# Selective scan: the input term from scaled, transposed tiles made on three engines, in place of broadcast rows of B

**Trace summary.** The page is one execution under the profiler, slowest core; times in us unless marked ns, Lnnn a source line. Parts: engine busy times, 40 slices in busy tenths (PEclk is TensorE's granted clock), DMA queues, the critical chain, the costliest instruction groups (busy, mean ns, idle before and its releaser), DMA issues. The chain is left out here.

```text
span 1985.9 us, 48067 instructions
## 1 busy us (share of the span) xinstructions
PE 1802.7 (91%) x18622; PEld 959.6 (48%) x18622; DVE 1586.5 (80%) x3424; ACT 1176.8 (59%) x2365; POOL 593.2 (30%) x556
## 2 busy tenths in 40 slices
PE   6888888999799999999999978888888999999987
PEld 2444454444355555555444434444543555555544
DVE  7899966566789999896656568999668989999955
ACT  4676623222268888787422246766353888888855
POOL 3899931000200000004000027999531000000042
PEclk9899998999789999999999988999996999999999
DMA  5443300311312222222031113434013222232200
GB/s 161 121 129 127 128 11 0 83 52 37 105 31 51 51 51 51 51 39 42 1 81 51 40 41 115 134 124 131 11 29 96 49 55 55 55 55 55 33 23 22
DMA packets 68800, 127.94 MB, mean 64 GB/s; under 512 B 20343, under 2 KB 30852, under 8 KB 67164
## 3 DMA queue, kind: packets, MB, share of 16 engines
q1 hardware_dynamic: 68284, 124.34, 24.6%
q10 hardware_dynamic: 288, 0.52, 0.1%
HBM read 107.15 MB, written 16.48 MB: 62 GB/s over the span
## 5 line engine op out<-in xcount | busy, mean ns | idle before, releaser
L1791 ACT ACTIVATE a_probs<-a_ps_k 128x512 f32<-128x512 f32 (+3 forms) x1280 | 599.4, 544 | 218.1 <-PE a_ps_k L1690 136.7
L1672 PE MATMUL a_ps_q<-a_k_op,a_q_op 84*32 84x512 bf16 (+7 forms) x5120 | 536.4, 366 | 24.7 <-DMA a_k_op<-a_k_parts 9.2
L1855 DVE TENSOR_REDUCE a_maxes<-a_ps_q 128x1 f32<-128x512 f32 x768 | 504.6, 686 | 66.5 <-PE a_ps_q L1672 63.9
L1686 PE MATMUL a_ps_k<-a_q_op,a_k_op 87*32 87x512 bf16 (+7 forms) x5120 | 513.5, 351 | 3.3 <-ACT a_probs L1791 2.7
L1708 PE MATMUL a_ps_o<-a_probs,a_vh 128*32 128x512 f32 (+3 forms) x2752 | 316.4, 505 | 0.8 <-ACT a_probs L1791 0.8
L1672 PEld LDWEIGHTS a_ps_q<-a_k_op,a_q_op 72*32 72x32 bf16 (+1 forms) x5120 | 187.2, 97 | 171.4 <-DVE a_maxes L1855 69.0
L1852 DVE CUSTOM_DVE_ANT_0 a_ps_q<-a_ps_q,all_c_mask_q 128x128 f32<-128x128 f32 (+3 forms) x512 | 248.3, 496 | 5.7 <-PE a_ps_q L1672 4.7
L1686 PEld LDWEIGHTS a_ps_k<-a_q_op,a_k_op 75*32 75x32 bf16 (+1 forms) x5120 | 184.3, 96 | 129.7 <-ACT a_probs L1791 77.4
L1113 ACT ACTIVATE e_silu<-e_psg,all_me_b 128x512 f32<-128x512 f32 x128 | 87.8, 687 | 227.9 <-PE e_psg L1045 227.9
L1936 POOL CAST a_max_parts<-a_neg_max 128x16 bf16<-128x16 f32 x32 | 6.3, 197 | 706.4 <-DVE a_neg_max L1860 706.4
L1196 DVE SCALAR_TENSOR_TENSOR e_mid<-e_psv,all_me_b,e_silu 128x512 f32<-128x512 f32 x128 | 95.8, 750 | 126.7 <-PE e_psv L1047 122.7
(11 more groups left out here) (297 smaller groups left out, 2587.6 us busy)
## 6 DMA issues: line engine op xcount, KB each, us to landing
m0st_c_rows<-m_bc_rows SPq DMA_DIRECT2D x32, 512.0 KB
e_w_rows<-e_comb SPq DMA_DIRECT2D x64, 256.0 KB, 3.3
m1st_c_rows<-m_bc_rows SPq DMA_DIRECT2D x32, 512.0 KB
a_q_op<-a_q_parts SPq DMA_DIRECT2D x30, 288.0 KB
a_k_op<-a_k_parts SPq DMA_DIRECT2D x30, 288.0 KB
m0st_b_rows<-m_bc_rows SPq DMA_DIRECT2D x32, 256.0 KB
m1st_b_rows<-m_bc_rows SPq DMA_DIRECT2D x32, 256.0 KB
a_outputs<-a_o_sb SPq DMA_DIRECT2D x448, 18.0 KB
```

Of the source, the lines that this page charges most:

```text
L1672: last = pe.matmul(ps_q[32 * r:32 * r + 32, use % QB, 0:width], q_op[h % SLOT][0:NR, part(t, r)], k_op[h % SLOT][0:NR, kc * CH:kc * CH + w ...
L1686: last = pe.matmul(ps_k[32 * r:32 * r + 32, b % KB, 0:width], k_op[h % SLOT][:, part(j, r)], q_op[h % SLOT][:, c * CH + first:c * CH + fir ...
L1791: act.activation(probs[:, n % PSLOT, 0:width], ps_k[:, b % KB, 0:width], ACT.Exp).then_inc(exp_done, 1)
L1855: dve.tensor_reduce(found, bank, AX.X, ALU.max).then_inc(q_read, 1)
```

**Timings so far.**

- median of 3 runs: 1986.76 us
- span of the profiled execution: 1985.9 us
- scan loop of block 0, stretch 61 to 251 us: VectorE busy: 179.78 us of 190
- same stretch: GpSimd busy: 180.02 us
- same stretch: TensorE matmul busy: 161.92 us
- same stretch: ScalarE busy: 126.38 us
- same stretch: granted TensorE clock: 0.98

**Reference program.**

```python
x_dbl = u @ x_proj_w.T                     # u: [2048, 256]
dt, Bm, Cm = x_dbl[:, :8], x_dbl[:, 8:24], x_dbl[:, 24:40]
delta = softplus(dt @ dt_proj_w.T + dt_proj_b)
A = -exp(A_log)                            # [256, 16]
def step(h, inp):                          # over the 2048 tokens
    d_t, u_t, b_t, c_t = inp
    dA = exp(d_t[..., None] * A)
    h = dA * h + (d_t * u_t)[..., None] * b_t[:, None, :]
    y = einsum('bdn,bn->bd', h, c_t)
    return h, y
y = (scan(step) + u * D) * silu(z)
```

**Modification.** For each tile of 128 tokens, `du` of both halves is turned once, so that tokens lie on the partitions (`du_T`, 128x256 per tile). In each step the eight tiles of the stretch are multiplied by their B column, a scalar per partition: five on ScalarE, one on VectorE, two on GpSimd (in the first step six on VectorE, two on GpSimd). TensorE turns the scaled tiles back into the drive: eight 128x128 turns per half. The rows of B, the bf16 parts, the diagonals, VectorE's multiply, GpSimd's part product and ScalarE's copy are gone. The C reads get four buffers in place of two, TensorE's order in a step becomes turn, sum, turn, sum, and two of the four products `delta * u` move to GpSimd. Cut to its core:

```diff
+UNITS = SCT // P
+READS = 4
+UNITS_FIRST = ["dve"] * 6 + ["pool"] * 2
+UNITS_BY = ["act"] * 5 + ["dve"] + ["pool"] * 2
...
+            def place(q, h):
+                if q:
+                    pe.wait_ge(scanned, NH2 * (q - 1) + h + 1)
+                for j in range(UNITS):
+                    if h == 0:
+                        who = (UNITS_FIRST if q == 0 else UNITS_BY)[j]
+                        pe.wait_ge(unit_sem[who], units_made(who, q, j))
+                    last = pe.transpose(drive[:, h, tile(j)], units[q % 2][:, j, tile(h)], g["ident"][:, :])
+                last.then_inc(driven, 1)
...
             for q in range(STEPS):
...
+                if q + 1 < STEPS:
+                    place(q + 1, 0)
+                if q:
+                    sum_states(q - 1, 1)
+                if q + 1 < STEPS:
+                    place(q + 1, 1)
+                if q == 0:
+                    pe.wait_ge(du_copied, NC)
+                sum_states(q, 0)
+            sum_states(STEPS - 1, 1)
...
             for q in range(STEPS):
                 exps(q, 0)
...
+                ahead = units_by("act", q + 1) if q + 1 < STEPS else []
+                for j in ahead[:len(ahead) // 2]:
+                    unit(q + 1, j)
                 exps(q, 1)
                 carry_over(q - 1, 0)
+                for j in ahead[len(ahead) // 2:]:
+                    unit(q + 1, j)
                 carry_over(q - 1, 1)
...
+            def unit(q, j):
+                dve.wait_ge(du_copied, NB * (q // NS + 1))
+                if q >= 2:
+                    dve.wait_ge(driven, NH2 * (q - 1))
+                dve.tensor_scalar(units[q % 2][:, j, :], du_T[:, UNITS * (q // NS) + j, :], b_scale(q, j), None,
+                                  ALU.mult).then_inc(dve_units, 1)
...
-            make_drive(0)
...
+            for q in range(STEPS):
+                if q + 1 < STEPS:
+                    for j in units_by("dve", q + 1):
+                        unit(q + 1, j)
+                scan(q, 0)
...
+                scan(q, 1)
...
+                    pool.tensor_tensor(read[reading(q, h)][:, :], state[half(q, h)][:, :], c_rows[q % 2][:, :],
+                                       ALU.mult).then_inc(read_ready, 1)
+                    if h == 0 and q + 2 < STEPS:
+                        for j in units_by("pool", q + 2):
+                            unit(q + 2, j)
```

More of the change, by code:

```diff
@@ L216, in mamba, with mamba_state @@
             delta = mi.sb("delta", [P, NH2, TOK])
-            du = mi.sb("du", [P, NH2, TOK])
-            bc3 = mi.sb("bc3", [SPL * 2 * NS, TOK], BF16)
-            bc_dram = nc.dram_tensor(tag + "_bc_rows", (2 * NS, TOK), F32, kind="Internal").ap()
+            bc_dram = nc.dram_tensor(tag + "_c_rows", (NS, TOK), F32, kind="Internal").ap()
             neg_a = mi.sb("neg_a", [P, NH2, NS])
             diag_d = mi.sb("diag_d", [P, NH2, P])
-            du_T = mi.sb("du_T", [P, NSC, TPC, P])
-            b_cols = mi.sb("b_cols", [P, NSC, TPC, XDBL])
-            mamba_state(nc, g, w, tag + "st", x, xn, u, gate, delta, du, du_T, b_cols, bc3, bc_dram, neg_a, diag_d, normed, loads)
+            du_T = mi.sb("du_T", [P, NT, D_IN])
+            b_cols = mi.sb("b_cols", [P, NT, XDBL])
+            mamba_state(nc, g, w, tag + "st", x, xn, u, gate, delta, du_T, b_cols, bc_dram, neg_a, diag_d, normed, loads)
         finish(gate)
-def mamba_state(nc, g, w, tag, x, xn, u, gate, delta, du, du_T, b_cols, bc3, bc_dram, neg_a, diag_d, normed, loads):
+def mamba_state(nc, g, w, tag, x, xn, u, gate, delta, du_T, b_cols, bc_dram, neg_a, diag_d, normed, loads):
     with ExitStack() as ctx:
@@ L237, in mamba_state @@
             me = Memory(nc, early, tag + "in")
+            raw = me.sb("raw", [P, NH2, CONV - 1 + TOK])
             xT = me.sb("xT", [P, TOK])
-            raw = me.sb("raw", [P, NH2, CONV - 1 + TOK])
             xd = me.sb("xd", [P, TOK])
[L241 to L251, removed]
+        with ExitStack() as early:
+            du = Memory(nc, early, tag + "in").sb("du", [P, NH2, TOK])
+        later = [m.sb(f"later{s}", [P, SCT]) for s in range(4)]
+        m.sb("between", [P, NH2 * (CONV - 1)])
+        c_rows, read, decay = [m.sb("c_rows0", [P, SCT])], [m.sb(f"read{s}", [P, SCT]) for s in range(2)], []
+        decay += [m.sb(f"decay{s}", [P, SCT]) for s in range(3)]
+        state = [m.sb(f"state{s}", [P, SCT]) for s in range(2)]
+        c_rows.append(later[0])
+        read += later[1:3]
+        state.append(later[3])
+        units = [m.sb(f"units{s}", [P, UNITS, D_IN]) for s in range(2)]
         carry = m.sb("carry", [P, NH2, NS])
@@ L269, in mamba_state @@
         delta_ready = m.sem("delta_ready")
-        du_ready = m.sem("du_ready")
+        du_ready = [m.sem(f"du_ready{c}") for c in range(NC)]
         a_exp = m.sem("a_exp")
         chain = m.sem("chain")
[L273 to L277, removed]
         c_stored = [m.sem(f"c_stored{k}") for k in range(NSC)]
@@ L282, in mamba_state @@
         du_copied = m.sem("du_copied")
-        rows_spread = m.sem("rows_spread")
         c_loaded = [m.sem(f"c_loaded{s}") for s in range(2)]
-        b_loaded = [m.sem(f"b_loaded{s}") for s in range(2)]
         decay_ready = m.sem("decay_ready")
[L287 to L291, removed]
+        act_units = m.sem("act_units")
+        dve_units = m.sem("dve_units")
+        pool_units = m.sem("pool_units")
+        driven = m.sem("driven")
         scanned = m.sem("scanned")
@@ L299, in mamba_state @@
         STEPS = NSC * NS
-        MADE = SCT - CH
-        STACKED = 16 * SPL * NC // 2
         block = ctx.enter_context(nc.Block())
@@ L311, in mamba_state, with turned_du @@
         items += [("dt", c, h) for c in range(1, NC) for h in range(NH2)]
-        bank_of = [k % RING for k in range(TAIL)] + [0, 1, 6, 2, 3, 4, 5, 6, 7]
+        bank_of = [k % RING for k in range(TAIL)] + [0, 1, 2, 3, 4, 5, 0, 1, 2]
+        du_banks = [3, 6, 4, 6]
         reader = {"u": raw_copied, "xd": xd_ready, "dt": delta_ready, "gate": gate_ready}
-        def at_bank(b):
-            return acc[:, b, :] if b < RING else turned[:, b - RING, :]
         def bank(what, c, h=0):
-            return at_bank(bank_of[items.index((what, c, h))])
+            return acc[:, bank_of[items.index((what, c, h))], :]
+        def turned_du(c):
+            first = du_banks[c]
+            return acc[:, first:first + 2, :] if first < RING else turned[:, :, :]
         def reads(what, c, h):
@@ L329, in product_made @@
             return items.index((what, c, h)) + 1
-        def early_chunk(k):
-            return k * SCT // CH
         def time(q, first=0, last=SCT):
@@ L341, in half, with reading, b_scale, units_by @@
             return (NH2 * q + h) % 3
+        def reading(q, h):
+            return (NH2 * q + h) % READS
+        def b_scale(q, j):
+            return b_cols[:, UNITS * (q // NS) + j, RANK + q % NS:RANK + q % NS + 1]
+        def units_by(who, q):
+            return [j for j in range(UNITS) if (UNITS_FIRST if q == 0 else UNITS_BY)[j] == who]
+        def units_made(who, q, j):
+            return sum(len(units_by(who, p)) for p in range(q)) + units_by(who, q).index(j) + 1
+        unit_sem = {"act": act_units, "dve": dve_units, "pool": pool_units}
@@ L343, in _, with turn_b @@
         @block.tensor
         def _(pe):
-            def turn_b():
+            def turn_b(k):
                 pe.wait_ge(norm.copied, NC)
-                for k in range(NSC):
-                    pe.wait_ge(xd_ready, early_chunk(k) + 1)
+                for c in range(NB * k, NB * (k + 1)):
+                    pe.wait_ge(xd_ready, c + 1)
                     for j in range(TPC):
-                        at = (TPC * k + j) * XDBL
-                        last = pe.transpose(turned[:, 1, at:at + XDBL], xd[0:XDBL, tile(TPC * early_chunk(k) + j)], g["ident"][0:XDBL, 0:XDBL])
+                        at = (TPC * (c - NB * k) + j) * XDBL
+                        last = pe.transpose(turned[:, k, at:at + XDBL], xd[0:XDBL, tile(TPC * c + j)], g["ident"][0:XDBL, 0:XDBL])
@@ L352, in turn_b, with turn_du @@
                 last.then_inc(b_turned, 1)
-            def turn_du(k):
-                pe.wait_ge(du_ready, early_chunk(k) + 1)
-                pe.wait_ge(delta_ready, NH2 * (k + 1) + 1)
+            def turn_du(c):
+                pe.wait_ge(du_ready[c], 1)
+                if c == 0:
+                    pe.wait_ge(delta_ready, NH2 * 2)
+                elif c == 1:
+                    pe.wait_ge(b_copied, 2)
+                elif c == 2:
+                    pe.wait_ge(delta_ready, NH2 * 2 + 1)
+                    pe.wait_ge(du_copied, 1)
+                else:
+                    pe.wait_ge(du_copied, 2)
+                out = turned_du(c).rearrange("p b (j h d) -> p b j h d", h=NH2, d=P)
@@ L357, in turn_du @@
                 for j in range(TPC):
```

(237 more changed lines are left out.)

**Outcome.** The edit cost 1.2% of the run time.

The kernel after took 2011.29 us (median, 2008.67 to 2012.2), against 1987.89 us for the kernel before beside it: a ratio of 1.0115, with a 95% interval of 1.0094 to 1.0136. The change made the kernel slower by about 23 us; the forecast was 14 us faster, and 2011 us lies outside its range.

The account below looks back on a forecast made before the run. GpSimd was to bound the scan step at about 5.8 us: 0.1 us less in 31 steps, 3 us a block, plus about 4 us from start and end, over two blocks about 14 us, so 1973 us, range 1946 to 1999.

Parts of the forecast that it names:

- the price of a GpSimd tile: Scan loop, GpSimd: each of two 128x256 tiles about 0.4 us, 0.28 us by elements alone plus a fixed part.
- a dear GpSimd tile: Rival in the scan loop: GpSimd's tile takes 0.65 us, step 6.3 us, time about 2000 us; chance of slower 0.22.
- the forecast step of 5.8 us: Scan loop: GpSimd's reads 4.67 us, two tiles 0.8 us and 0.35 us lost to VectorE's tile; before 5.9 us.
- start and end: Outside the steady steps: about 4 us more gain a block, from reads without gaps and gating hidden behind GpSimd's backlog.
- the case in which the engines do not hold each other up: Scan loop: if the lock between VectorE and GpSimd does not bite, step 5.5 us and time near 1948 us.
- The price of the shared access for GpSimd: Scan loop: VectorE and GpSimd hold each other up, so VectorE's tile always costs full GpSimd 0.35 us a step.
- That VectorE could wait without setting the step: Scan loop: VectorE, at 4.9 us, can wait up to 0.9 us for GpSimd without setting the step.
- TensorE and ScalarE held, as forecast: Scan loop: beside 3.6 us of sums TensorE has 2.2 us for sixteen turns, 0.14 us each; ScalarE has room.

**Why the prediction was wrong.**

**The cause.** The change makes the kernel slower because GpSimd sets the step of the scan, and the two tiles that it was given cost it 1.86 us where the product that it gave up had cost 1.27 us. A step is two reads of 2.36 us each and those tiles: 6.49 us from one step to the next after (the records overlap a little), against 5.91 us before. With nothing altered but these two tiles, computed as x * b + 0.0 in place of x * b, a tile takes 0.50 us in place of 0.94 us, the step 5.61 us, and the kernel 1966.42 us in place of 2011.29 us. With the two tiles handed to ScalarE the kernel takes 1944.93 us.

**The step that failed: the price of a GpSimd tile.** I took 0.4 us a tile, from an instruction of the same kind on the same engine that scaled 768 elements in 0.83 us. It measured 0.94 us. The row was of another form: it multiplies and adds, while the tile only multiplies. When that very instruction was split into a multiplication and an addition, the two took 2.15 and 2.14 us; a tile with a multiplication and an addition of constants took 0.42 us, close to the 0.4 us assumed. I had named a dear GpSimd tile as the strongest way to a slower kernel, but put it at 0.65 us and the time at 2000 us; 0.94 us gave 2011 us. Two times (0.94 - 0.4) us is 1.1 us a step, and the forecast step of 5.8 us would have become 6.9 us by that; it was 6.49 us, because of the next point. Two of my other sums were loose: 0.4 us over 62 steps is 24.8 us, and start and end were to give 8 us, so the case of the dear tile comes to 2004 us, not 2000 us, and the case in which the engines do not hold each other up to 1954 us, not 1948 us.

**The price of the shared access for GpSimd was wrong too.** I expected VectorE's tile to wait for GpSimd, and in turn to cost GpSimd 0.35 us a step. The first half held: the tile took 2.07 us (median) beside a full GpSimd and 0.33 us (median) in the kernel that hands GpSimd's two tiles to ScalarE, where GpSimd was idle at the start of most of them. Beside the full GpSimd, the tile ended 0.15 us (median of 64) behind the end of the GpSimd instruction in which it had begun. This agrees with the Trainium skill, SBUF — State Buffer, section "Who interferes with whom", by which VectorE's scaling can take a second pair of ports that GpSimd also uses, and the later of the two stands still until the other is done. The second half did not hold: with VectorE's tile moved to ScalarE the step fell from 6.49 to 6.45 us only (means), so it cost GpSimd about 0.04 us. In one step of the kernel after, VectorE's tile ends at 160.82 us; reckoned back by the 0.33 us that it takes alone, which is an estimate, it begins to run at about 160.5 us, near the end of GpSimd's read (160.66 us). GpSimd's next instruction starts at 160.64 us, so only the last 0.2 us of the tile lie beside it.

**That VectorE could wait without setting the step was right.** Its tile filled VectorE to 139 of 140 us, but with that tile on ScalarE the kernel took 2004.81 us, 1.0094 of the kernel before, with an interval that overlaps that of the change (1.0115); VectorE then idled 1.10 + 0.64 us a step.

**TensorE and ScalarE held, as forecast.** I allowed each turn 0.14 us. With the two tiles moved from GpSimd to ScalarE, TensorE was busy for 140 of 140 us and the step was 5.2 us; less 3.44 us for four sums (eight instructions at 0.43 us apart), that is 0.11 us a turn. In the kernel after, ScalarE was busy for 95 of 140 us.

**Start and end gave more than forecast.** I had put them at about 4 us a block. 31 steps at 0.58 us more are 18.0 us a block, but the profiled blocks grew by 11.7 and 7.8 us, so start and end gave 6.3 and 10.2 us, and the loss came out smaller for it. GpSimd's first read came later (by 6.0 us in the first block; by 2.0 us in the second, counted from its first turn), but between the first read and the end of the last one GpSimd needed only 5.7 and 5.8 us more: before it had idled 12.0 us ahead of its reads, after it hardly idled at all. The two blocks make 19.5 of the 24.5 us between the profiled executions; 0.8 us more lie between the blocks and 4.3 us behind them, in stages that the change does not touch. Behind the second block TensorE was for longer at the lower of its two clock levels (1.2 GHz in place of 2.4): the granted clock averaged 0.95 against 0.97 in the kernel before, and TensorE was busy for 547.1 us in place of 541.2 us with the same work; whether that is the cause of the 4.3 us was not tried.

**What stays open** is why GpSimd's scaling with one operation is slower than with two; the runs show that it is, with a multiplication alone, with an addition alone, with a constant and with a column, but not what happens inside.

**What to carry to other kernels.**

Price an instruction by a row of its own form, with as many operations and the same kinds of operands, before it goes onto the engine that is full; the name of the operation is not enough, and here it was off by more than a factor of two. Where GpSimd scales by one factor, try it as a multiplication with an addition of zero. And an engine that stands in a long instruction may only be spending a wait there: take the instruction away before calling it the limit.

**What the runs showed of the hardware.**

- GpSimd's scaling of fp32 tiles with one operation took 0.60 us for 128 elements, 0.94 us for 256 (both with a column), and 2.15 us for 768 (with a constant); with a multiplication and an addition it took 0.50 us for 256 with a column, 0.42 us for 256 and 0.83 us for 768 with constants. At 256 and 768 elements the extra operation makes it quicker by a factor of 1.9 to 2.6.
- A scalar per partition in place of a constant cost GpSimd 0.07 us a tile with one operation (939 against 869 ns) and 0.08 us with two (501 against 424 ns).
- A one-operation scaling, which reads one tensor, cost 2.6 ns an element, no less than GpSimd's product of two tensors, 2.36 us for 1024 elements or 2.3 ns an element.
- VectorE's 128x256 scaling took 0.33 us with GpSimd idle and 2.07 us with GpSimd full, where it ended 0.15 us behind GpSimd's read, while GpSimd lost about 0.04 us a step by it.
